# Integer decode on two-byte pairs, and a batch's last attention head moved beside the next batch's first

**Profiler page.** How to read it: one execution, slowest core, us unless ns; L and a number is a source line. 1 busy time by engine, 2 the same in 40 slices (tenths; PEclk the granted TensorE clock), 3 DMA queues, 4 the chain that set the end, 5 groups by cost and what they waited for, 6 DMA issues and landing times.

```text
span 14009.0 us, 237592 instructions
## 1 busy us (share of the span) xinstructions
PE 9308.6 (66%) x66479; PEld 8121.3 (58%) x66479; DVE 8862.9 (63%) x34439; ACT 5634.4 (40%) x15166; POOL 10145.1 (72%) x10520
## 2 busy tenths in 40 slices
PE   2566520002777877777877777787777787777776
PEld 1455520001566766666766667676666676666665
DVE  9666643334766666666666666666666666666663
ACT  0233300001444544444544444454444454444442
POOL 0677777775577777777777777777777777777777
PEclk9777755555788888888888888888888888888887
DMA  5000012221233333333333333333333333333333
GB/s 212 10 7 6 6 37 22 22 22 20 81 108 108 108 110 108 108 108 108 108 108 110 108 108 108 108 109 111 108 108 108 108 108 109 110 108 109 108 108 100
DMA packets 584657, 1255.95 MB, mean 90 GB/s; under 512 B 207145, under 2 KB 309050, under 8 KB 574652
## 3 DMA queue, kind: packets, MB, share of 16 engines
q0 software_dynamic: 466976, 1089.02, 28.7%
q1 hardware_dynamic: 107132, 140.66, 2.9%
q10 hardware_dynamic: 9504, 12.98, 0.3%
HBM read 1153.16 MB, written 88.80 MB: 89 GB/s over the span
## 4 chain that ended last, share of the span: by engine, by line
DVE 33%; PE 18%; issue 12%; POOL 8%; ACT 3%; DVEq 1%; DMA 1%; POOLq 0%; ACTq 0%; PEldq 0%
POOL ring L1356 8%; PE kT_ps L1515 4%; PE v_ps L1516 4%; DVE diag L2094 4%; DVE pair_sum L2065 2%; DVE pair_sum L2069 2%; DVE found L2071 2%; DVE vals_i L2022 2%; DVE rest L2021 2%; DVE vals_i L2024 2%; PE wide L1496 1%; DVE vals L2020 1%; PE wide L1380 1%; DVE pair_sum L2050 1%; DVE vals L2023 1%
## 5 line engine op out<-in xcount | busy, mean ns | idle before, releaser
L1356 POOL DMA_INDIRECT ring<-in_memory,index x8192 | 7894.9, 964 | 2668.4 <-issue 2403.2
L1515 PE MATMUL kT_ps<-diag,ring 128*128 128x128 f32 x16384 | 3553.4, 303 | 162.1 <-DMA ring<-in_memory,index 162.0
L1516 PE MATMUL v_ps<-ring,diag 128*128 128x128 f32 x16384 | 3542.1, 301 | 41.7 <-issue 41.2
L1515 PEld LDWEIGHTS kT_ps<-diag,ring 128*128 128x128 f32 x16384 | 2879.4, 220 | 236.4 <-issue 119.5
L1516 PEld LDWEIGHTS v_ps<-ring,diag 128*128 128x128 f32 x16384 | 2851.7, 218 | 0.0
L842 POOL DMA_INDIRECT sorted_src<-moved,place x1120 | 1114.5, 995 | 706.3 <-DVE place L754 378.1
L931 POOL DMA_INDIRECT rows<-node_table,index x1056 | 999.0, 946 | 341.8 <-issue 335.4
L1717 ACT ACTIVATE diag<-ident,mem_w 128x128 f32<-128x128 f32 x4096 | 1244.7, 386 | 0.2 <-issue 0.2
L2094 DVE TENSOR_SCALAR diag<-ident,mem_w 128x128 f32<-128x128 f32 x4096 | 870.0, 301 | 227.7 <-PE v_ps L1516 191.6
L1011 PE MATMUL ends_ps<-ident,ends 128*32 128x128 f32 x3 | 0.8, 413 | 1402.8 <-DVEq L1167 1402.8
L1780 DVE SCALAR_TENSOR_TENSOR x<-wide,w_exp,x 128x128 f32<-128x128 f32 x512 | 179.2, 350 | 1152.6 <-PE wide L1372 1152.2
(11 more groups left out here) (470 smaller groups left out, 21459.5 us busy)
## 6 DMA issues: line engine op xcount, KB each, us to landing
ring<-in_memory,index POOLq DMA_INDIRECT x8192
running<-zero_row SPq DMA_DIRECT2D x48, 1024.0 KB, 26.3
routed<-in_route_wr SPq DMA_DIRECT2D x128, 257.0 KB
sorted_src<-moved,place POOLq DMA_INDIRECT x1120, 2.1
rows<-node_table,index POOLq DMA_INDIRECT x1056, 2.9
segment_first<-zero_row SPq DMA_DIRECT2D x16, 1024.0 KB, 17.9
running<-state ACTq DMA_DIRECT2D x66, 192.0 KB, 2.1
adjT<-in_adjT SPq DMA_DIRECT2D x128, 64.0 KB, 1.8
```

Source lines behind the costliest of these rows:

```text
L1356: pool.indirect_dma_start(out=ring[:, (h % 2) * TOP + k, :], out_offset=None, in_=io["memory"], in_offset=bass.IndirectOffsetOnAxis(ap=ind ...
L1515: pe.matmul(kT_ps[:, 0:D], row[:, 0:D], d, start=(k == 0), stop=(k == TOP - 1))
L1516: last = pe.matmul(v_ps[:, 0:D], d, row[:, D:2 * D], start=(k == 0), stop=(k == TOP - 1))
```

**Timings so far.**

| what | us |
|---|---|
| median of 3 runs | 14007.59 (14006.93 to 14009.92) |
| the profiled execution's own time | 14010.72 |
| its span | 14009.0 |
| GpSimd busy | 10145.1 (72%) |
| TensorE matmul busy | 9308.6 (66%) |
| VectorE busy | 8862.9 (63%) |
| ScalarE busy | 5634.4 (40%) |

**Computes.**

```python
def _pk(x, Wq_pk, pk_keys):  # NUM_KEYS 128, PK_TOPK = FINAL_TOPK = 16
    q = (x @ Wq_pk).reshape(b, n, P, HEADS, DIM_KEY).transpose(2, 0, 1, 3, 4)
    sim = jnp.einsum('pbnhd,pkhd->pbnhk', q, pk_keys)
    scores, idx = jax.lax.top_k(sim, PK_TOPK)
    idx0 = idx[0]
    idx1 = idx[1] * NUM_KEYS
    index = (idx0[..., :, None] + idx1[..., None, :]).reshape(b, n, HEADS, PK_TOPK * PK_TOPK)
    score = (scores[0][..., :, None] + scores[1][..., None, :]).reshape(b, n, HEADS, PK_TOPK * PK_TOPK)
    final_scores, pk_idx = jax.lax.top_k(score, FINAL_TOPK)
    final_indices = jnp.take_along_axis(index, pk_idx, axis=-1)
    return (jax.nn.softmax(final_scores, axis=-1), final_indices)

q = (x @ Wq).reshape(b, n, HEADS, DIM) * DIM ** (-0.5)           # HEADS = 8
kv_scores, indices = _pk(x, Wq_pk, pk_keys)
ind = indices + offsets[None, None, :, None]
k = jnp.einsum('bnhk,bnhkd->bnhd', kv_scores, keys_table[ind])   # 16 rows for each node and head
v = jnp.einsum('bnhk,bnhkd->bnhd', kv_scores, values_table[ind])
sim = jnp.where(causal, jnp.einsum('bihd,bjhd->bhij', q, k), neg)
out = jnp.einsum('bhij,bjhd->bhid', jax.nn.softmax(sim, axis=-1), v)
return out.transpose(0, 2, 1, 3).reshape(b, n, HEADS * DIM) @ Wo
```

**Patch.** The loop's turn has 32 hops; hops 25, 27, 29 and 31 take two pieces of the front each. The attention of the last head of batch b is done in hops 0 to 3 of the next batch's back, so a batch's output is stored a turn later, and after the last turn each engine runs four hops for the last batch. The accumulator is loaded for a batch in hop 3, after the last head of the batch before has been added. In the decode the small integers are kept as bfloat16, the digit is written twice side by side, and the comparison goes over pairs of elements. ScalarE's part of the back changes as TensorE's does. Lines that hold only blanks are left out.

```diff
@@ -35,7 +35,7 @@
 HEADS, TOP, KEYS, RING, HALF = 8, 16, 128, 32, 8
 MHA_HEADS, HID, EXP0, EXP2 = 8, 2 * D, 4, 8
-HOPS = 4 * (HEADS + 1)
+HOPS, DOUBLE_HOPS = 4 * HEADS, (25, 27, 29, 31)
 GATED_FIRST, EARLY_STATES = 1, 20
 WEIGHTS = {
@@ -168,7 +168,7 @@
         gate = sb("gate", [P, B, 4])
         causal = sb("causal", [P, P])
-        count16 = sb("count16", [P, TOP])
+        count16 = sb("count16", [P, TOP], BF16)
         head_base = sb("head_base", [P, HEADS * TOP])
         head_mask = sb("head_mask", [P, MHA_HEADS])
         rank = sb("rank", [P, 4])
@@ -1242,14 +1242,15 @@
         vals = sb("vals", [P, 4, TOP], F32, c)
         vals_i = sb("vals_i", [P, 4, TOP], mybir.dt.uint32, c)
-        vals_f = sb("vals_f", [P, 4, TOP], F32, c)
+        vals_f = sb("vals_f", [P, 4, TOP], BF16, c)
         sims = sb("sims", [P, 4, 4 * KEYS], F32, c)
         rest = sb("rest", [P, 4 * KEYS], F32, c)
         pair_sum, pair_rest = tiles("pair_sum pair_rest", [P, 2 * TOP * TOP])
         best = sb("best16", [P, 2, TOP], F32, c)
         best_i = sb("best_i", [P, 2, TOP], mybir.dt.uint32, c)
         digit = sb("digit", [P, 2, TOP], mybir.dt.uint32, c)
-        digit_f = sb("digit_f", [P, 2, TOP], F32, c)
+        digit_f = sb("digit_f", [P, 2 * TOP, 2], BF16, c)
+        picked = sb("picked", [P, 2 * TOP * TOP], BF16, c)
         found = sb("found", [P, 2, 2, TOP], F32, c)
         soft, soft_sum = sb("soft", [P, 2, TOP], F32, c), sb("soft_sum", [P, 2], F32, c)
         index_next, index = sb("index_next", [P, HEADS * TOP], I32, c), sb("index4", [P, HEADS * TOP], I32, c)
@@ -1272,6 +1273,12 @@
         S = {n: sem("l_" + n, c) for n in names.split()}
         rows_in = [sem(f"rows_in{j}", c) for j in range(4)]
         block = c.enter_context(nc.Block())
+
+        def attends(batch, h):
+            return h >= 1 or not isinstance(batch, int) or batch > 0
+
+        def weighs(batch):
+            return not isinstance(batch, int) or batch < B
         def run(eng, body, own=None, links=0):
@@ -1294,12 +1301,12 @@
         assert used_words <= RING * 2 * D
         gate_carried = diag[:, :, :].rearrange("p a c -> p (a c)")[:, 0:HI * NCH].rearrange("p (n c) -> p n c", c=NCH)
         gate_passes = (slice(0, GATED_FIRST), slice(GATED_FIRST, HI))
-        GATE_HOP, GATE_MARKS = 15, (5, 11, 17)
+        GATE_HOP, GATE_MARKS = 11, (5, 11, 17)
         def hop_by_hop(front, choice, back, extra=None):
             for hop in range(HOPS):
-                if front:
+                for _ in range(1 + (hop in DOUBLE_HOPS) if front else 0):
                     assert next(front, "end") != "end"
                 if back:
                     back(hop // 4, hop % 4)
@@ -1327,11 +1334,15 @@
                     wait(sp, S["conv_made"], 2 * b)
                     sp.dma_start(adjT[:, :], io["adjT"][bass.ds(b, 1), :, :].rearrange("o n d -> (o n) d"))\
                         .then_inc(S["adj_in"], 16)
-                if back:
-                    wait(sp, S["out_tile"], b - 1)
-                    sp.dma_start(io["out"][bass.ds(b - 2, 1), :, :].rearrange("o n d -> (o n) d"), xo[:, :])\
-                        .then_inc(S["stored"], 16)
+                if back and attends(b - 2, 0):
+                    store(b - 3)
+
+            def store(batch):
+                wait(sp, S["out_tile"], batch + 1)
+                sp.dma_start(io["out"][bass.ds(batch, 1), :, :].rearrange("o n d -> (o n) d"), xo[:, :])\
+                    .then_inc(S["stored"], 16)
             run(sp, body)
+            store(B - 1)
             sp.wait_ge(S["stored"], 16 * B)
         @block.gpsimd
@@ -1520,7 +1531,7 @@
             def back(batch, h, q):
                 n = HEADS * batch + h
-                attend, weigh = h >= 1, h < HEADS
+                attend, weigh = attends(batch, h), weighs(batch)
                 if attend and q == 0:
                     wait(pe, S["kv_ready"], n)
                     wait(pe, S["q_ready"], n)
@@ -1535,12 +1546,12 @@
                         .then_inc(S["out_made"], 1)
                 if attend and q == 3:
                     wait(pe, S["out_ready"], n)
-                    pe.matmul(att_ps[:, D:2 * D], oT_mem[:, :], mem_wo[:, h - 1, :], start=True, stop=True)\
+                    pe.matmul(att_ps[:, D:2 * D], oT_mem[:, :], mem_wo[:, (h - 1) % HEADS, :], start=True, stop=True)\
                         .then_inc(S["out_y"], 1)
                 if weigh and q == 3:
                     wait(pe, S["zH_ready"], batch + 1)
-                    wait(pe, S["acc_made"], n if h == 0 else n - 1)
+                    wait(pe, S["acc_made"], n - 1)
                     pe.matmul(att_ps[:, 0:D], mem_wq[:, h * D:(h + 1) * D], zH[:, :], start=True, stop=True)\
                         .then_inc(S["q_made"], 1)
                 if weigh:
@@ -1556,6 +1567,8 @@
             def body(b, has_front, has_choice, has_back):
                 hop_by_hop(has_front and front(b), None, has_back and (lambda h, q: back(b - 2, h, q)))
             run(pe, body)
+            for q in range(4):
+                back(B, 0, q)
         @block.scalar
@@ -2061,15 +2076,17 @@
                         link(dve.tensor_scalar(digit[:, :, :], best_i[:, :, :], 4, None, ALU.logical_shift_right))
                     else:
                         link(dve.tensor_scalar(digit[:, :, :], best_i[:, :, :], 15, None, ALU.bitwise_and))
-                    link(dve.tensor_copy(digit_f[:, :, :], digit[:, :, :]))
-                    link(dve.tensor_tensor(pair_sum[:, :].rearrange("p (k a) -> p k a", a=TOP),
-                                           digit_f[:, :, :].rearrange("p h k -> p (h k)").unsqueeze(2)
-                                           .to_broadcast([P, 2 * TOP, TOP]),
-                                           count16[:, :].unsqueeze(1).to_broadcast([P, 2 * TOP, TOP]), ALU.is_equal))
-                    link(dve.tensor_tensor(grid(pair_sum), grid(pair_sum),
+                    link(dve.tensor_copy(digit_f[:, :, :], digit[:, :, :].rearrange("p h k -> p (h k)").unsqueeze(2)
+                                         .to_broadcast([P, 2 * TOP, 2])))
+                    pairs = [P, 2 * TOP, TOP // 2, 2]
+                    link(dve.tensor_tensor(picked[:, :].rearrange("p (k a two) -> p k a two", a=TOP // 2, two=2),
+                                           digit_f[:, :, :].unsqueeze(2).to_broadcast(pairs),
+                                           count16[:, :].rearrange("p (a two) -> p a two", two=2).unsqueeze(1)
+                                           .to_broadcast(pairs), ALU.is_equal))
+                    link(dve.tensor_tensor(grid(picked), grid(picked),
                                            halves[:, s, :, :].unsqueeze(2).to_broadcast(shape), ALU.mult))
                     link(dve.tensor_reduce(found[:, s, :, :].rearrange("p h k -> p (h k)"),
-                                           pair_sum[:, :].rearrange("p (k a) -> p k a", a=TOP), AX.X, ALU.add))
+                                           picked[:, :].rearrange("p (k a) -> p k a", a=TOP), AX.X, ALU.add))
                 if part == 4:
                     if j == 0:
                         wait(dve, S["index_copied"], 2 * batch)
@@ -2115,22 +2132,26 @@
                 if attend and q == 1:
                     wait(dve, S["exp_mem"], n)
                     link(dve.reciprocal(inv_mem[:, :], sum_mem[:, :]))
-                if h + 1 < HEADS and q == 2:
+                if weigh and h + 1 < HEADS and q == 2:
                     weights_on_diagonals(n + 1, h + 1)
                 if h + 1 == HEADS and q == 2 and has_choice:
                     take_weights(batch + 1, True)
                 if attend and q == 3:
                     wait(dve, S["out_y"], n)
-                    if h == HEADS:
-                        wait(dve, S["stored"], 16 * batch)
-                    else:
+                    if weigh:
                         wait(dve, S["q_made"], n + 1)
-                    out = xo if h == HEADS else x_cur
+                    if h == 0:
+                        wait(dve, S["stored"], 16 * (batch - 1))
+                    out = xo if h == 0 else x_cur
                     dve.scalar_tensor_tensor(out[:, :], att_ps[:, D:2 * D], inv_mem[:, :], x_cur[:, :],
                                              ALU.mult, ALU.add).then_inc(S["acc_made"], 1)
                     wait(dve, S["acc_made"], n)
-                    if h == HEADS:
+                    if h == 0:
                         dve.sem_inc(S["out_tile"], 1)
+                if weigh and h == 0 and q == 3:
+                    plain()
+                    link(dve.tensor_copy(x_cur[:, :],
+                                         x_all[:, bass.ds(batch, 1), :].rearrange("p o d -> p (o d)")))
             def body(b, has_front, has_choice, has_back):
                 others = gate_columns(1) if isinstance(b, int) and b == 0 else None
@@ -2144,9 +2165,9 @@
                     copy_index(b - 1, 1)
```

(4 more changed lines are left out.)

**After the run.** The kernel now needs 0.58% less time.

The kernel with the change takes 13928.42 us (median of 5 runs, 13918.67 to 13929.33), the kernel before 14006.93 us beside it; the ratio is 0.9942, with a 95% interval from 0.9931 to 0.9953. It is 78.5 us, or 0.56%, faster, and the time lies 56 us under the predicted range. The profiled execution has a span of 13927.5 us (before: 14009.0).

The account below looks back on a forecast made before the run. The prediction took GpSimd's indirect gathers to bound the kernel and credited only 4.4 us of decode ahead of the first gather: 14008 - 4 = 14004 us, with a range from 13984 to 14028 us.

Parts of the forecast that it names:

- GpSimd bounds the kernel and the other engines don't make it wait: From 3591.0 to 13989.3 us GpSimd issues 8192 gathers, one every 1.269 us; no pause looked at was over 0.3 us.
- the first wait: GpSimd's wait for the first index tile, 164.0 us, claimed to be the only long one.
- neither part of the change alters what a gather costs: In the loop, number and cost of gathers stay; a turn of 128 gathers stays at about 162 us.
- The way to the slower side: 2-byte operations hold GpSimd back for a tenth of 6.7 us a turn: 64 turns add 43 us, 14047 us.
- the reverse: A gather a little shorter because VectorE is less busy could give as much as the 43 us of the slower side.
- 4.4 us fewer lie ahead of the first gather: One batch's decode runs before the first index tile is ready; its shorter VectorE operations save 4.4 us there.
- removing four hops changes nothing while the gathers set the pace: In the loop, four hops fewer a turn leave the number and cost of gathers, and the turn's about 162 us, unchanged.

**Why the prediction was wrong.**

**The main cause of the measured outcome** is that the 2-byte decode holds GpSimd's gathers less. Two VectorE operations of each decode, both with two inputs in SBUF, went from 0.69 to 0.43 us; a gather that starts while one is in flight (over 50 ns behind its start, with over 0.13 us of it left) gets on only when it has ended. The gathers' busy time fell from 7894.9 to 7815.6 us, 79 of the 81.5 us between the two spans. With the decode change alone the kernel took 0.9942 of the time before (13919.89 us), the same ratio as with both changes; with the hop change alone it took 1.0058 (14084.19 us). With the 4-byte operations cut into quarters, the gathers were 70 us shorter although VectorE was 503 us busier. With equal VectorE time, sums with two SBUF inputs made the gathers 77 us longer in all than reductions with one.

**That GpSimd bounds the kernel and the other engines don't make it wait: right for the kernel before.** Its pauses sum to 2504 us, or 0.306 us a gather, and all but 15 are the 0.30 to 0.32 us that stand before a gather anyway. That is also why the 79 us of shorter gathers came through to the end. The prediction called the first wait the only long one; the 15, of up to 1.5 us, are 9 us in all beyond it.

**That neither part of the change alters what a gather costs: this is the step that failed.** The prediction took the gather's 0.946 us median for its price and kept a turn at 162 us. The mean, 964 ns, stood in the page of the profile, and the prediction's own 1.269 us from gather to gather is more than 0.946 and 0.3 us. So 7894.9 - 8192 x 0.946 = 145 us of the kernel before were holds, and 111 us of them fell on the two operations that the change shortens. The turn of 128 gathers went from 162.5 to 161.1 us (10398.3 and 10312.1 us over 64). The sum should have had a term of about -80 us, where it had 0. The 1469 ns that the prediction read as the longest gather was the trace of it; one look at what VectorE did beside such a gather would have given the sign.

**The way to the slower side, 2-byte operations that hold GpSimd back: right in its kind, wrong in sign.** They do hold it, 23.5 us in all. But the prediction counted their 6.7 us a turn alone and not what the 4-byte operations they replace had cost, 111.3 us. It did name the reverse, a gather a little shorter because VectorE is less busy, as worth as much as its 43 us, and gave it no weight in the sum. The direction was right; the size was 79 us, and the cause is not how busy VectorE is, as the cut 4-byte operations show.

**That 4.4 us fewer lie ahead of the first gather: not met.** The first gather came 3.8 us later. From the first gather of the node states (L1191) to the first of the memory's rows it took 253.0 us before, 249.9 with the decode alone, 263.9 with the hops alone and 261.6 with both. So the decode gave 3.1 us or 2.3 us there, and the new order of hops took 11 to 12 us, which the prediction did not have. What in the first turns costs it was not tried; the hop change also starts a part of VectorE's work in the first turn at hop 11 instead of 15 (`GATE_HOP`).

**That removing four hops changes nothing while the gathers set the pace: true only with the faster decode.** A turn of the loop is cut into hops, in each of which every engine issues a piece of its work; the gathers fill a ring of buffers, whose slots TensorE gives back. With the 4-byte decode the removed hops made the pauses between the gathers grow by 82 us. About half of that stands where TensorE gives slots back late, the other half at the gathers right behind, with nothing named. With the 2-byte decode the shorter turn cost nothing between the first and the last gather (10312.1 us against 10314.1 with the decode alone). Why the 32-hop turn computes more slowly than the 36-hop one stays open. The waits tell only that GpSimd waits for TensorE's slots, not which chain delays TensorE.

**What to carry to other kernels.**

Compare the mean and the longest duration of an engine's instruction with its median, and look up what the other engines ran beside the long ones: count times mean minus median, 145 us here, is the most that ending the holds could give, and the change got 79 us of it. Where GpSimd issues gathers back to back, make VectorE's operations with two SBUF inputs short, by 2-byte numbers rather than by cutting them up: cutting shortened the gathers as well (by 70 us), but VectorE's added 503 us made the kernel 2.2% slower. And two parts of a change are to be timed apart: here one carried the gain, and the other alone would have lost 81 us.

**What the runs showed of the hardware.**

A TENSOR_TENSOR with both inputs in SBUF that began over 50 ns before an indirect gather, and has over about 0.13 us left when it starts, makes the gather end about 0.82 us after the operation's end. At 0.69 us that is up to 0.52 us on top of 0.946 us. Where a gather starts less than 40 ns behind the operation, the operation is held instead: no such gather of the kernel after took over 0.955 us, and its comparisons took 0.49 us for 0.425. An operation that begins over 0.1 us into a gather is not held (610 of them, none over 694 ns). The same operations at the same length cost different sums in different schedules: the two of the 4-byte decode held gathers for 111 us in 36 hops and for 92 us in 32. A TENSOR_REDUCE of the same length and a TENSOR_TENSOR with one input in PSUM add nothing (0 and 1 ns over 329 and 62 gathers). A 4-byte TENSOR_SCALAR from SBUF to SBUF on 128x128 adds 34 ns on average over 654 gathers; the Trainium skill, VectorE: DVE Perf Modes, section "The perf-mode tier table", gives that operation a two-fold mode on 4-byte numbers in SBUF, for which the Trainium skill, SBUF — State Buffer, section "Who interferes with whom", names the same lock. The hold agrees with that; whether these operations, 0.301 us each, ran in that mode no run here shows.

Two bounds lay within a few per cent, the pace of the gathers and the turn of the computing engines. In the kernel after, VectorE's extra reductions (8984.3 - 8608.6 = 376 us busy) came through almost whole: from the first gather to the last 10682.6 us instead of 10312.1, 370 us more.
